# A sparse layer of experts: row loads eight tiles ahead and before the stores, three spare weight slots, shares computed later

## The diff under test

The buffer of rows has eight slots in place of six. In the loop, the load of tile j + 8 is issued before the store of tile j - 3. The weight buffer has 35 slots in place of 32: three experts of the second group are loaded with the first group's, into slots of their own, and the other 29 follow in the loop into slots that are free. The number of the slot is worked out on VectorE with two more operations (`wraps`). The shares are computed after the places instead of before the counts.

```diff
--- before.py
+++ after.py
@@ -3040,18 +3040,18 @@
     N, NE = 64, 32
     G = 2 * TT
     W = 6 * P
-    X, Y, R = 6, 4, 8
+    X, Y, R, SPARE = 8, 4, 8, 3
     ctx, sb, ps, sem = scope(nc, m)
     with ctx:
         w_gate, rev = sb("gate", [P, KD, N]), sb("rev", [P, NE])
         tri, count = sb("tri", [P, P]), sb("count", [P, 1])
-        w = sb("w", [P, NE, W])
+        w = sb("w", [P, NE + SPARE, W])
         mx, sums = sb("mx", [P, G]), sb("sums", [P, G])
         total = sb("total", [P, N])
         n_tiles = sb("n_tiles", [P, 2, NE])
         ends = sb("ends", [P, 2, 2, 2 * NE])
         base, begun = sb("base", [P, 2, NE]), sb("begun", [P, 2, NE])
-        expert = sb("expert", [P, 2])
+        expert, wraps = sb("expert", [P, 2]), sb("wraps", [P, 1])
         where = sb("where", [P, 2, G])
         places = sb("places", [P, 2, G], U32)
         shares = sb("shares", [P, 2, G])
@@ -3110,6 +3110,8 @@
                     sp.dma_start(buf, t[name]).then_inc(loaded, 16)
                 for e in range(NE):
                     sp.dma_start(w[:, e, :], t["l_experts"][e]).then_inc(w_in[0], 16)
+                for e in range(SPARE):
+                    sp.dma_start(w[:, NE + e, :], t["l_experts"][NE + e]).then_inc(w_in[1], 16)
 
                 def load_x(g, j):
                     n = tile(g, j)
@@ -3125,16 +3127,16 @@
                     sp.dma_start(slots_y[g][j * P:(j + 1) * P, :], y[:, n % Y, :]).then_inc(y_stored[n % Y], 16)
 
                 for g in range(2):
-                    for j in range(min(X, GROUP_TILES)):
+                    for j in range(X):
                         load_x(g, j)
-                    for j in range(GROUP_TILES):
-                        store_y(g, j)
+                    for j in range(GROUP_TILES + 3):
                         if j + X < GROUP_TILES:
                             load_x(g, j + X)
-                        if g == 0 and 0 <= j - 15 < NE - 1:
-                            sp.dma_start(w[:, j - 15, :], t["l_experts"][NE + j - 15]).then_inc(w_in[1], 16)
-                    if g == 0:
-                        sp.dma_start(w[:, NE - 1, :], t["l_experts"][2 * NE - 1]).then_inc(w_in[1], 16)
+                        if j >= 3:
+                            store_y(g, j - 3)
+                            e = j - 3 - 15 + SPARE
+                            if g == 0 and SPARE <= e < NE:
+                                sp.dma_start(w[:, e - SPARE, :], t["l_experts"][NE + e]).then_inc(w_in[1], 16)
                 for k in range(Y):
                     sp.wait_ge(y_stored[k], 16 * len(range(k, 2 * GROUP_TILES, Y)))
 
@@ -3191,7 +3193,7 @@
                         last = nc.tensor.transpose(xT_ps[n % 2][:, k * P:(k + 1) * P], x_in[:, n % X, k * P:(k + 1) * P],
                                                    m.ident[:, :])
                     last.then_inc(xT_full, 1)
-                    chosen_expert[n] = pe.value_load(ex[0:1, g, j:j + 1], min_val=0, max_val=NE - 1)
+                    chosen_expert[n] = pe.value_load(ex[0:1, g, j:j + 1], min_val=0, max_val=NE + SPARE - 1)
 
                 def up(g, j):
                     n = tile(g, j)
@@ -3288,15 +3290,6 @@
                 nc.vector.tensor_tensor(total[:, :].rearrange("p (g n) -> p g n", g=2), pre[:, G - 2:G, :], both[:, G - 2:G, :],
                                         ALU.add).then_inc(chosen, 1)
 
-                dve.wait_ge(valued, 1)
-                chain.step(nc.vector.tensor_reduce(sums[:, :], val, AX.X, ALU.add))
-                chain.step(nc.vector.reciprocal(sums[:, :], sums[:, :]))
-                chain.step(nc.vector.tensor_scalar(sums[:, :], sums[:, :], 0.5, None, ALU.mult))
-                chain.step(nc.vector.tensor_tensor(val, val, spread(sums), ALU.mult))
-                for k, one in enumerate((one1, one2)):
-                    chain.step(nc.vector.tensor_tensor(tmp, val, one, ALU.mult))
-                    chain.step(nc.vector.tensor_reduce(shares[:, k, :], tmp, AX.X, ALU.add))
-
                 dve.wait_ge(counted, 1)
                 chain.step(nc.vector.tensor_scalar(flat(n_tiles[:, :, :]), total_ps[:, 0:N], 1.0 / P, 127 / 128 - 0.5 + 1 / 256,
                                                    ALU.mult, ALU.add))
@@ -3309,7 +3302,11 @@
                 end = ends[:, 1, :, NE:]
                 chain.step(nc.vector.tensor_scalar(begun[:, :, :], end, count[:, 0:1], None, ALU.is_le))
                 chain.step(nc.vector.tensor_reduce(expert[:, :], begun[:, :, :], AX.X, ALU.add))
-                nc.vector.tensor_scalar(expert[:, :], expert[:, :], float(NE - 1), None, ALU.min).then_inc(mapped, 1)
+                chain.step(nc.vector.tensor_scalar(expert[:, :], expert[:, :], float(NE - 1), None, ALU.min))
+                chain.step(nc.vector.tensor_scalar(wraps[:, :], expert[:, 1:2], float(SPARE), -float(NE + SPARE),
+                                                   ALU.is_ge, ALU.mult))
+                nc.vector.scalar_tensor_tensor(expert[:, 1:2], expert[:, 1:2], float(NE), wraps[:, :],
+                                               ALU.add, ALU.add).then_inc(mapped, 1)
                 chain.step(nc.vector.tensor_tensor(base[:, :, :], end, n_tiles[:, :, :], ALU.subtract))
                 chain.step(nc.vector.tensor_scalar(base[:, :, :], base[:, :, :], float(P), None, ALU.mult))
                 chain.step(nc.vector.tensor_tensor(
@@ -3319,6 +3316,15 @@
                     chain.step(nc.vector.tensor_tensor(tmp, eq, one, ALU.mult))
                     chain.step(nc.vector.tensor_reduce(where[:, k, :], tmp, AX.X, ALU.add))
                 nc.vector.tensor_copy(places[:, :, :], where[:, :, :]).then_inc(placed, 1)
+
+                dve.wait_ge(valued, 1)
+                chain.step(nc.vector.tensor_reduce(sums[:, :], val, AX.X, ALU.add))
+                chain.step(nc.vector.reciprocal(sums[:, :], sums[:, :]))
+                chain.step(nc.vector.tensor_scalar(sums[:, :], sums[:, :], 0.5, None, ALU.mult))
+                chain.step(nc.vector.tensor_tensor(val, val, spread(sums), ALU.mult))
+                for k, one in enumerate((one1, one2)):
+                    chain.step(nc.vector.tensor_tensor(tmp, val, one, ALU.mult))
+                    chain.step(nc.vector.tensor_reduce(shares[:, k, :], tmp, AX.X, ALU.add))
 
                 def gated(g, j):
                     n = tile(g, j)
```

## The program it belongs to

```python
def _moe_group(x2, router_w, wg, wu, wd, top_k):
    logits = x2 @ router_w
    scores = jax.nn.softmax(logits, axis=-1)
    expert_weights, expert_indices = lax.top_k(scores, top_k)
    flat_e = expert_indices.reshape(-1)
    flat_w = expert_weights.reshape(-1)
    flat_t = jnp.repeat(jnp.arange(T), top_k)
    order = jnp.argsort(flat_e)
    tok = flat_t[order]
    xs = x2[tok]
    group_sizes = jnp.bincount(flat_e, length=n_experts).astype(jnp.int32)
    gate = lax.ragged_dot(xs, wg, group_sizes)
    up = lax.ragged_dot(xs, wu, group_sizes)
    ys = lax.ragged_dot(jax.nn.silu(gate) * up, wd, group_sizes)
    ys = ys * flat_w[order][:, None]
    return jnp.zeros_like(x2).at[tok].add(ys)
...
out0 = _moe_group(x2, router_w0, wg0, wu0, wd0, TOP_K)
out1 = _moe_group(x2, router_w1, wg1, wu1, wd1, TOP_K)
out = (out0 * TOP_K + out1 * TOP_K) / (TOP_K + TOP_K)
```

## Where the time went without the edit

| what | value |
|---|---|
| median of three runs | 5270.84 us (5267.04 to 5286.33) |
| profiled execution | 5270.31 us, span 5268.5 us |
| PE busy | 4349.4 us (83%) |
| DVE busy | 3168.1 us (60%) |
| ACT busy | 2318.5 us (44%) |
| POOL busy | 1096.3 us (21%) |
| granted TensorE clock, mean | 0.917 |
| the last layer's experts | about 4979 to 5268.5 us of the span |
| the 94 tiles on TensorE | about 5022.8 to 5235.6 us of the span |

### Its profile

The page is one execution under the profiler, slowest core; times in us unless marked ns, Lnnn a source line. Parts: engine busy times, 40 slices in busy tenths (PEclk is TensorE's granted clock), DMA queues, the critical chain, the costliest instruction groups (busy, mean ns, idle before and its releaser), DMA issues. The chain is left out here.

```text
span 5268.5 us, 105210 instructions
## 1 busy us (share of the span) xinstructions
PE 4349.4 (83%) x41600; PEld 3395.0 (64%) x41676; DVE 3168.1 (60%) x5359; ACT 2318.5 (44%) x4075; POOL 1096.3 (21%) x813
## 2 busy tenths in 40 slices
PE   6999999999976347999877999997697999992266
PEld 4676767676754225888745888885586888871155
DVE  4777777777744664444334676664565676667712
ACT  2454545454523212444332666663334666651033
POOL 1334343434313420000030111010320111000012
PEclk9999999999988767999988999998798999996598
DMA  2111111111100003343101111110011111112264
GB/s 65 39 45 39 43 40 44 40 44 40 47 16 16 4 12 110 111 113 104 38 21 37 38 37 39 37 40 13 16 36 50 38 39 38 38 28 97 101 219 133
DMA packets 223149, 276.87 MB, mean 53 GB/s; under 512 B 34148, under 2 KB 192620, under 8 KB 221805
## 3 DMA queue, kind: packets, MB, share of 16 engines
q1 hardware_dynamic: 215820, 251.65, 16.4%
q0 software_dynamic: 6880, 18.85, 1.7%
HBM read 250.86 MB, written 29.88 MB: 53 GB/s over the span
## 5 line engine op out<-in xcount | busy, mean ns | idle before, releaser
L534 POOL TENSOR_TENSOR b_e_sum<-b_e_sum,b_e 128x1024 f32<-128x1024 f32 (+1 forms) x176 | 422.6, 2401 | 739.1 <-ACT b_e L740 739.1
L1247 DVE TENSOR_REDUCE b_max_parts<-b_maxima 128x4 f32<-128x1024 f32 (+1 forms) x448 | 497.7, 1111 | 112.3 <-PE b_maxima L1089 102.0
L839 DVE TENSOR_TENSOR b_eL<-b_e,b_eH 128x1024 fp32r<-128x1024 f32 (+1 forms) x208 | 445.8, 2143 | 121.2 <-ACT b_eH L743 119.7
L1216 ACT ACTIVATE b_e<-b_scores 128x1024 f32<-128x1024 f32 (+1 forms) x416 | 405.1, 1022 | 149.1 <-PE b_scores L1110 149.1
L740 ACT ACTIVATE b_e<-b_pair 128x1024 f32<-128x1024 f32 (+1 forms) x208 | 213.1, 1025 | 434.0 <-PE b_pair L603 434.0
L1259 DVE TENSOR_TENSOR b_e_of_both<-b_e 128x1024 f32<-128x1024 f32 x192 | 235.2, 1225 | 277.4 <-ACT b_e L1216 277.4
L792 DVE TENSOR_REDUCE b_max_parts<-b_pair 128x1 f32<-128x1024 f32 (+1 forms) x256 | 252.2, 988 | 210.8 <-PE b_pair L577 210.7
L603 PE MATMUL b_pair<-b_qH,b_kHX 128*128 128x512 f32 (+1 forms) x832 | 346.2, 416 | 5.0 <-DVE b_qS L807 2.6
L1062 PE MATMUL b_kv<-b_cX,b_w_hi 128*128 128x256 f32 (+1 forms) x896 | 260.1, 302 | 94.7 <-ACT b_values L1202 72.4
L1106 PE MATMUL b_scores<-b_q_of_pair,b_keys 32*128 32x128 f32 x6656 | 313.4, 300 | 8.8 <-ACT b_e L1216 7.5
L1192 ACT ACTIVATE b_keys<-b_kv,b_bk_bv 128x256 f32<-128x256 f32 (+1 forms) x448 | 181.3, 455 | 263.1 <-PE b_kv L1062 263.1
(11 more groups left out here) (540 smaller groups left out, 11745.5 us busy)
## 6 DMA issues: line engine op xcount, KB each, us to landing
b_raw<-in_ctx_tiles_dram SPq DMA_DIRECT2D x192, 256.0 KB, 2.8
b_raw<-in_ctx_tiles_dram SPq DMA_DIRECT2D x208, 224.0 KB, 2.5
b_w<-in_l_experts_dram SPq DMA_DIRECT2D x64, 384.0 KB, 10.8
b_ctx_for_stats<-in_ctok_dram SPq DMA_DIRECT2D x96, 193.0 KB, 2.5
b_ctx_tok<-in_ctok_dram SPq DMA_DIRECT2D x96, 192.0 KB, 2.7
b_xT<-in_ctxT_dram SPq DMA_DIRECT2D x48, 256.0 KB
slots_x<-zero_rows SPq DMA_DIRECT2D x94, 128.0 KB, 1.8
b_x_in<-slots_x SPq DMA_DIRECT2D x94, 128.0 KB, 2.5
```

The lines of the kernel that those rows point to most:

```text
L534: nc.gpsimd.tensor_tensor(es[0:KT[n], u, :], es[0:KT[n], u, :], e[0:KT[n], s, :], ALU.add).then_inc(es_added, 1)
L839: nc.vector.tensor_tensor(eL[r, s, :], e[r, s, :], eH[r, s, :].bitcast(F32), ALU.subtract).then_inc(eL_ready, 1)
L1216: nc.scalar.activation(e[0:n, s, o, :].rearrange("p (c r n) -> p r c n", c=KD, r=PAIRS), Q[0:n, :, o, :, :], ACT.Exp).then_inc(exp_done, 1)
L1247: nc.vector.tensor_reduce(mx[:, half * 4:half * 4 + 4, (v + ahead) % VISITS], M[:, :, :].rearrange("p x (y n) -> p (x y) n", y=2)[:, :, 0: ...
```

## Measured

Faster: a run takes 0.89% less time than it did.

| what | before | after |
|---|---|---|
| median | 5272.93 us (5267.04 to 5286.33, five runs) | 5234.09 us (5218.60 to 5236.61, five runs) |
| ratio to before | | 0.9911, 95% interval 0.9891 to 0.9932 |
| profiled execution | 5270.31 us, span 5268.5 us | 5219.00 us, span 5217.2 us |

By the ratio the change takes off 47 us (0.0089 x 5272.93), 36 to 58 by its interval. The medians are 38.8 us apart and the profiled executions 51.3. The latter reach the last layer's first product at 4966.6 and 4959.9 us, so 6.7 us of their difference lie in layers that the change doesn't touch. What the change does is read inside the last layer.

A forecast was written before the change was run, and what follows sets the result against it. It took TensorE to set the last layer's pace, except for late rows' loads under the weight loads; about 12 us off, shares cancelling against two added operations, some 2 us returning, about 10 us in sum: 5260 us, range 5252 to 5268.

The forecast's parts named there:

- There TensorE sets the pace: Last layer, about 290 us of 5270: between transfers TensorE is busy 17.94 us of 20 and passes 92 instructions.
- about 1.96 us a tile: TensorE's pace at nine instructions a tile, in the first group before the second group's weight loads and in the second group.
- the term that it did count: Rows' loads issued eight steps ahead: of 43.6 us waits, 15.7 open to a longer lead, about 12 come off.
- the loads' lead was far less than six tiles: Rows' load issued behind the store of a tile three steps further in the pipeline: six tiles ahead are really three.
- the waits for rows inside the groups would go: Last layer's groups: issued eight steps ahead, a load has about 15 us to land, so waits go except at the boundary.
- the boundary would keep one: Second group's first load still follows the first group's last store; the 5.46 us wait should shrink to about 2.
- moving the shares, with the two small operations, is worth nothing: Shares leave the stretch between choice and counts: half a microsecond gained, two small added operations take as much back.
- The rival it named: DMA, already 91% busy, stretches stores until output slots stall TensorE: 31 tiles at 0.5 us, about 5275 us; slower 0.02.
- 2 us of such waits: Some 2 us may return as waits for the four output slots, whose stores share a fuller DMA.

## Looking back

### Why the prediction missed the time

The prediction gave 5260 us (5252 to 5268) and a gain of about 10 us; the kernel took 5234.09, with a ratio of 0.9911 (0.9891 to 0.9932), 47 us by the ratio. 44.7 us of it were measured in the last layer's 94 tiles, from the first transposes to the last down product.

**The main cause, as measured.** The kernel before ran its tiles on a ring: down product of tile j, copy, issue of its store, issue of the load of tile j + 6 behind it, landing, transposes of tile j + 6. Only two steps of TensorE lay between the ends of that ring, and the load had about 2.1 us to land, where landing took 2.3 us in the second group and 3.8 while weights were loaded (medians). The change issues the load eight tiles ahead without waiting for a store, and TensorE passes a tile in 1.63 us in place of 1.96 (2.3 while weights were loaded). With eight row slots and the new order of the loads alone in the kernel before, the stretch of the 94 tiles fell from 212.3 to 170.6 us; with everything else of the change but the old order kept, it stayed at 209.1; all together gave 167.6. With eleven slots and the old order it took 170.4, so it is the lead that counts and not the load's place before or behind the store.

**The step that failed: "There TensorE sets the pace", "about 1.96 us a tile".** The prediction read 17.94 busy microseconds of 20 as TensorE near its own limit, and so allowed the tiles nothing beyond the waits that were named after the rows. They ran at 1.63 us a tile as soon as the rows came early: 25.9 us came off in the first group and 16.5 in the second, where no weights are loaded (at most some 1.2 of these through the clock, which stayed at 1.2 GHz for a shorter time after a shorter idle at the boundary). The sign lay in the trace before: in the timeline, next to tiles of 2.4 us, stood pairs of transposes 1.63 us apart (5168.28 and 5169.91 us), and on the chain that ended last the rows' load had 48% of the time in the middle of the weight loads and 16% in the second group. A mean that is made of two paces is no engine's pace. The busy column hid part of it. One late gate product began 0.83 us after its tile's transposes, where 0.22 is the usual distance, so it was 0.61 us late, and the profile shows 0.45 us of idle. Between the kernels matmul busy moved only from 90% to 100% of a stretch (17.94 to 20.00 of 20 us), while the tiles passed rose by 21% (92 to 111 instructions) and the weight loads' busy time by as much (13.93 to 16.86 us). The Trainium skill, in "Perfetto Trace Analysis", section "Identifying the Most-Contended Engine", says that TensorE's matmul busy share is no good measure of how close it is to its limit, and names the weight loads' busy share among what to use instead. The trace agrees, by the numbers just given.

**The size of the term that it did count.** It took 15.7 us as all that a longer lead could win, the waits that TensorE's list puts down to the rows, and counted about 12 of them. That fits 8.4 inside the groups (the boundary's wait on that list is 7.3) and 3.5 at the boundary, where it let a row load's landing of 5.46 go down to 2. The boundary gave 2.3 us and the groups 42.4. One late load cost more than its own wait. TensorE's sequencer read the number of the tile's expert (0.31 us, and 0.15 us of arithmetic) only after the transposes, and when it had just been held up, nothing was queued to hide that read: 0.17 us of waiting for rows was followed by 0.68 us of "issue". In sum the weight loads ahead of the gate and up product stood idle for 29.5 us under "issue"; with the loads early, 2.1 us are left. With that one read moved ahead of the wait, and the loads left late, the stretch took 193.7 us, 18.6 less than before. The two gains overlap: the earlier loads alone gave 41.7 us, the moved read alone 18.6, all of the change 44.7. No run had both the moved read and the early loads.

**What it had right.** That the loads' lead was far less than six tiles, though it called it three steps where two of TensorE's lay between, and that the waits for rows inside the groups would go: of 13 two are left, the start and the boundary. That the boundary would keep one: it went from 5.46 to 3.38 us on the chain of waits, where about 2 was forecast, and the whole boundary from 7.7 to 5.4 us. It is the spare slots that do this: the kernels with them have boundaries of 4.4 to 5.4 us, those without 7.7 to 8.2. And that moving the shares, with the two small operations, is worth nothing: from the layer's first product to the first scatter 32.4 us before, 32.3 after.

**The rival it named** was that a DMA that is 91% busy would stretch the stores until the four output slots stalled TensorE; 2 us of such waits stood in its sum. The stall did not come: one wait of 0.9 us for an output slot in the changed kernel, by ScalarE. (With the loads alone and no spare slots there were 14 of them, 8.9 us in all, and the stretch still took only 170.6 us.) The busy share was no limit. While the second group's weights are loaded, this is the DMA from 5071 to 5093 us of the kernel after:

```profile
DMA packets 5429, 8.64 MB, mean 393 GB/s; under 512 B 605, under 2 KB 3632, under 8 KB 5428
```

Its share, a sum of the packets' times, is 1.05. In the kernel before it was 0.88 with 273 GB/s (5062 to 5120 us). With the new order of the loads alone it was 1.05 with 398 GB/s (5060 to 5090 us), so the rate rose because more was asked for: a tile brings 128 KB of rows, 128 KB of results and 384 KB of weights, 0.66 MB, and that is some 285 GB/s at 2.3 us a tile and 400 at 1.63 (estimates from these sizes and paces). A row load's landing rose from 3.8 to 5.6 us under the weight loads, and no tile waited for it. In the Trainium skill, "DMA: Bandwidth & Descriptors", section "Rules for kernel authors", stands the advice to issue a DMA early and wait on its semaphore late, so that its fixed cost overlaps. The trace agrees, as the longer landings cost no tile anything.

**What stays open.** The last layer's first product starts anywhere from 4957.5 to 4978.6 us in seven profiled executions, one of each kernel, behind layers that are the same in all. No run looked for the reason. It spreads the totals by more than the smaller effects told of here, which is why those are read from the stretch.

### What to carry to other kernels

Before an engine's pace is taken as its own, look in the timeline for the shortest distance between two of its rounds, ask for the chain that ended last in each stretch, and follow each load back to what it was issued behind: a load behind a store in one queue inherits the store's wait, and a lead of six tiles may be two steps of time. Count idle that is named "issue" behind a short DMA wait as part of that wait's price. Where loads come late, a register read of the sequencer placed ahead of the wait rather than behind it wins time (18.6 us here); where they came early, the read cost nothing that could be seen in its old place. Three slots with the load issued at once served nearly as well as eight where only rows moved (81.7 against 80.5 us for the second group); more depth is needed where another stream shares the queue (96.4 against 81.8 us for the first).

### What the hardware showed that was not expected

A DMA busy share of 0.88 to 0.91 went with 273 to 280 GB/s in one kernel and a share of 1.05 with 393 to 396 GB/s in the other, with the same sizes of transfers: a share near 0.9 did not mean that no more could be moved. And a read of one number into a register, 0.31 us on TensorE's sequencer, cost nothing visible where the queue was ahead (1.63 us a tile with the read behind the transposes) and much where it had just been held up: 18.6 us over 94 tiles.
